# A post-norm attention-free block with top-2 experts: merged transfers, a reordered last norm, and half a reciprocal as a power on GpSimd

### What is the reference?

```python
V = X @ Wv;  K = exp(X @ Wk);  Q = sigmoid(X @ Wq)
O = cumsum(K * V, axis=1) / (cumsum(K, axis=1) + 1e-6) * Q      # along the tokens
x = layernorm(X + O @ Wc)
rw = softmax(x.mean(axis=1) @ Wr + br)                          # one routing for each batch
tk_w, tk_i = top_k(rw, 2);  tk_w = softmax(tk_w)
out = sum over the two experts of tk_w * (gelu(x @ W1[e] + b1[e]) @ W2[e] + b2[e])
y = layernorm(out + x) * gamma + beta
result = layernorm(x + y)
```

### Which lines change?

- The K weights and the transposed input stand in one array, so the K weights and batch 0's input come in one transfer of 192 KB. The V and Q weights go first on ScalarE's queue, W_c second.
- b2 is stored with W2, broadcast over the 128 partitions, and comes in the same transfer (320 KB where 256 KB and 64 KB came singly). Each batch has four expert transfers, not six.
- The expert index is read without a runtime bounds check.
- VectorE inverts the first half of batch 0's key sums; GpSimd makes the second half as a power of -1, between the K*V products of batches 0 and 1.
- The last batch's u and output swap buffers, and its operations on VectorE and ScalarE stand in another order; the third norms of batches 5 and 6 are split into tiles between the roots.

```diff
-            sp.dma_start(xt[:, 0:S], xt_d[:, 0:S]).then_inc(in_xt[0], 16)
-            sp.dma_start(wkvqc[:, D:3 * D], wkvqc_d[:, D:3 * D]).then_inc(in_vq, 16)
+            sp.dma_start(kx[:, 0:D + S], kx_d[:, 0:D + S]).then_inc(in_xt[0], 16)
             sp.dma_start(xt[:, S:2 * S], xt_d[:, S:2 * S]).then_inc(in_xt[1], 16)
...
-                    expert.append(sp.value_load(top_i[b % R][0:1, k:k + 1], min_val=0, max_val=E - 1))
+                    expert.append(nc.values_load(
+                        top_i[b % R][0:1, k:k + 1], engines=(ET.SP,), min_val=0, max_val=E - 1,
+                        skip_runtime_bounds_check_because="the index search over E columns gives 0 to E - 1"))
...
-                                 w2_d[bass.ds(e, 1), :, :].rearrange("e p n -> (e p) n")).then_inc(w2_in[s], 16)
-                    sp.dma_start(b2[s][:, :], b2_d[bass.ds(e, 1), :].partition_broadcast(128)
-                                 .rearrange("p e d -> p (e d)")).then_inc(b2_in[s], 16)
+                                 w2b_d[bass.ds(e, 1), :, :].rearrange("e p n -> (e p) n")).then_inc(w2_in[s], 16)
...
-            act.dma_start(wkvqc[:, 0:D], wkvqc_d[:, 0:D]).then_inc(in_k, 16)
-            act.dma_start(wkvqc[:, 3 * D:4 * D], wkvqc_d[:, 3 * D:4 * D]).then_inc(in_c, 16)
+            act.dma_start(wvqc[:, 0:2 * D], wvqc_d[:, 0:2 * D]).then_inc(in_vq, 16)
+            act.dma_start(wvqc[:, 2 * D:3 * D], wvqc_d[:, 2 * D:3 * D]).then_inc(in_c, 16)
...
+            def norm3_tile(b, t):
+                if t == 0:
+                    act.wait_ge(out_dma[b % 2], 16 * (b // 2))
+                    act.wait_ge(shift_ok[2], b + 1)
+                a = nc.scalar.activation(fin[b % 2][:, t, :], u[b % 2][:, t, :], ACT.Identity,
+                                         bias=shift[2][b % R][:, t:t + 1], scale=rstd[2][b % R][:, t:t + 1])
+                if t == NT - 1:
+                    a.then_inc(fin_ok, 1)
...
             load_sqrt()
-            norm3(5)
+            norm3_tile(5, 0)
             root_last(1, 0)
-            norm3(6)
+            norm3_tile(5, 1)
+            norm3_tile(6, 0)
+            root_last(2, 0)
             root_last(1, 1)
-            root_last(2, 0)
+            norm3_tile(6, 1)
             root_last(2, 1)
...
                 dve.wait_ge(k_sum_ok, b + 1)
-                nc.vector.reciprocal(k_inv[b % R][:, :], k_sum[b % R][:, :]).then_inc(k_inv_ok, 1)
+                n = S // 2 if b == 0 else S
+                nc.vector.reciprocal(k_inv[b % R][:, 0:n], k_sum[b % R][:, 0:n]).then_inc(k_inv_ok, 1)
...
                 dve.wait_ge(k_inv_ok, b + 1)
+                if b == 0:
+                    dve.wait_ge(k_inv_half_ok, 1)
...
             center_last(0)
             scale_eps_last(0)
             scale_last(0)
+            pair_stats_last(2, 0, u_last, u_last_ok[0])
             stats_place_last(1)
-            pair_stats_last(2, 0, u[(B - 1) % 2], u_last_ok[0])
             center_last(1)
-            scale_eps_last(1)
             scale_last(1)
             invert_root_last(2, 0)
-            pair_stats_last(2, 1, u[(B - 1) % 2], u_last_ok[1])
+            scale_eps_last(1)
+            pair_stats_last(2, 1, u_last, u_last_ok[1])
             finish_last(0)
             invert_root_last(2, 1)
             finish_last(1)
...
+            def invert_half():
+                pool.wait_ge(neg_one_ok, 1)
+                pool.wait_ge(k_sum_ok, 1)
+                nc.gpsimd.tensor_tensor(k_inv[0][:, S // 2:], k_sum[0][:, S // 2:], neg_one[:, :],
+                                        ALU.pow).then_inc(k_inv_half_ok, 1)
...
             k_times_v(0)
+            invert_half()
             k_times_v(1)
```

More of the change, by code:

```diff
@@ L9 @@
 AX = mybir.AxisListType
+ET = mybir.EngineType
 ATTN_EPS = 1e-6
@@ L13, with attention_free_moe_block @@
 TOP_K = 2
-def attention_free_moe_block(nc, xt_d, x_d, wkvqc_d, w1b_d, w2_d, b2_d, wr_d, rows_d, ident_d, out_d):
+def attention_free_moe_block(nc, kx_d, x_d, wvqc_d, w1b_d, w2b_d, wr_d, rows_d, ident_d, out_d):
     B, S, D = x_d.shape
     E = w1b_d.shape[0]
-    NF = w2_d.shape[2] // D
+    NF = w2b_d.shape[2] // D - 1
     F = NF * D
@@ L46, in sem @@
             return ctx.enter_context(nc.semaphore(name))
-        xt = sb("xt", [D, B * S])
+        kx = sb("kx", [D, D + B * S])
+        xt, xt_d = kx[:, D:D + B * S], kx_d[:, D:D + B * S]
         x_tok = sb("x_tok", [128, B * NT, D])
-        wkvqc = sb("wkvqc", [D, 4 * D])
+        wvqc = sb("wvqc", [D, 3 * D])
+        w_kvq = [kx[:, 0:D], wvqc[:, 0:D], wvqc[:, D:2 * D]]
         wc_half = sb("wc_half", [D, D])
@@ L62, in attention_free_moe_block @@
         neg_half = sb("neg_half", [128, NT])
+        neg_one = sb("neg_one", [128, S // 2])
         br_half = sb("br_half", [128, E])
@@ L98, in attention_free_moe_block @@
         w1b = [sb(f"w1b{s}", [D, F + NF]) for s in range(R * TOP_K)]
-        w2 = [sb(f"w2_{s}", [128, NF, D]) for s in range(R * TOP_K)]
-        b2 = [sb(f"b2_{s}", [128, D]) for s in range(R * TOP_K)]
+        w2 = [sb(f"w2_{s}", [128, NF + 1, D]) for s in range(R * TOP_K)]
+        b2 = [w2[s][:, NF, :] for s in range(R * TOP_K)]
         h_t = [sb(f"h_t{k}", [128, NF, S]) for k in range(TOP_K)]
@@ L119, in attention_free_moe_block @@
         last_stats = [[sb(f"last_stats{n}_{t}", [128, 2, 3]) for t in range(NT)] for n in range(3)]
+        u_last, fin_last = y[(B - 1) % 2], u[(B - 1) % 2]
         last_std = [[sb(f"last_std{n}_{t}", [128, 1]) for t in range(NT)] for n in range(3)]
@@ L139, in attention_free_moe_block @@
         last_out_ps = [out_ps[0][:, 0:D], h_ps[0][0][:, 0:D]]
-        in_k = sem("in_k")
         in_vq = sem("in_vq")
@@ L157, in attention_free_moe_block @@
         k_inv_ok = sem("k_inv_ok")
+        k_inv_half_ok = sem("k_inv_half_ok")
+        neg_one_ok = sem("neg_one_ok")
         kv_ok = sem("kv_ok")
@@ L194, in attention_free_moe_block @@
         w2_in = [sem(f"w2_in{s}") for s in range(R * TOP_K)]
-        b2_in = [sem(f"b2_in{s}") for s in range(R * TOP_K)]
         h_in_ps = [sem(f"h_in_ps{k}") for k in range(TOP_K)]
@@ L266, in store_last @@
                 sp.dma_start(out_d[B - 1, t * 128:(t + 1) * 128, :],
-                             fin[(B - 1) % 2][:, t, :]).then_inc(out_dma[(B - 1) % 2], 16)
+                             fin_last[:, t, :]).then_inc(out_dma[(B - 1) % 2], 16)
             fetch(0)
@@ L295, in project_first @@
                 pe.wait_ge(in_xt[b], 16)
-                pe.wait_ge(in_k if n == 0 else in_vq, 16)
+                pe.wait_ge(in_xt[0] if n == 0 else in_vq, 16)
                 if b == 1 and n == 2:
                     pe.wait_ge(q_tanh_ok, 1)
-                pe.matmul(first_kvq_ps[b][n], wkvqc[:, n * D:(n + 1) * D], xt[:, b * S:(b + 1) * S], start=True,
+                pe.matmul(first_kvq_ps[b][n], w_kvq[n], xt[:, b * S:(b + 1) * S], start=True,
                           stop=True).then_inc(ready, 1)
@@ L306, in project @@
                 pe.wait_ge(in_xt[pieces(GB * g) - 1], 16)
-                pe.matmul(kvq_ps[g % 2][n][:, :], wkvqc[:, n * D:(n + 1) * D], xt[:, g * GS:(g + 1) * GS],
+                pe.matmul(kvq_ps[g % 2][n][:, :], w_kvq[n], xt[:, g * GS:(g + 1) * GS],
                           start=True, stop=True).then_inc(ready, 1)
@@ L775, in halve_wc @@
                 dve.wait_ge(in_c, 16)
-                nc.vector.tensor_scalar(wc_half[:, :], wkvqc[:, 3 * D:4 * D], 0.5, None, ALU.mult).then_inc(wc_ok, 1)
+                nc.vector.tensor_scalar(wc_half[:, :], wvqc[:, 2 * D:3 * D], 0.5, None, ALU.mult).then_inc(wc_ok, 1)
             def add_x(b):
@@ L870, in weigh_b2 @@
                 for k in range(TOP_K):
-                    dve.wait_ge(b2_in[TOP_K * (b % R) + k], 16 * (b // R + 1))
+                    dve.wait_ge(w2_in[TOP_K * (b % R) + k], 16 * (b // R + 1))
                 dve.wait_ge(w_top_ok, b + 1)
@@ L904, in scale_w2_last @@
                 dve.wait_ge(w2_in[s], 16 * (b // R + 1))
-                nc.vector.tensor_scalar(w2[s][:, :, :], w2[s][:, :, :], w_top[b % R][:, k:k + 1], None,
+                nc.vector.tensor_scalar(w2[s][:, 0:NF, :], w2[s][:, 0:NF, :], w_top[b % R][:, k:k + 1], None,
                                         ALU.mult).then_inc(w2_scaled_ok[k], 1)
@@ L967, in scale_last @@
                 dve.wait_ge(last_std_ok[1][t], 1)
-                dve.wait_ge(fin_ok, b - 1)
-                nc.vector.scalar_tensor_tensor(out=u[b % 2][:, t, :], in0=x1_beta[b % R][:, t, :],
+                dve.wait_ge(z_ok, b - 1)
+                nc.vector.scalar_tensor_tensor(out=u_last[:, t, :], in0=x1_beta[b % R][:, t, :],
                                                scalar=last_std[1][t][:, :], in1=z[:, t, :], op0=ALU.mult,
@@ L977, in finish_last @@
                 dve.wait_ge(last_stats_ok[2][t], 1)
-                dve.wait_ge(out_dma[b % 2], 16 * (b // 2))
-                nc.vector.tensor_scalar(fin[b % 2][:, t, :], u[b % 2][:, t, :], last_stats[2][t][:, 0, 1:2],
```

(11 more changed lines are left out.)

### Where does the old version spend its time?

One profiled execution on the slowest core, in us unless ns is written; L12 is line 12 of the kernel. 1 busy time (PEld: TensorE's weight loads), 2 busy tenths in 40 slices (PEclk: granted clock), 3 DMA queues, 4 the chain that ended last, 5 costly groups with the idle time before them and its releaser, 6 DMA issues.

```text
span 87.1 us, 1986 instructions
## 1 busy us (share of the span) xinstructions
PE 80.9 (93%) x504; PEld 70.5 (81%) x504; DVE 71.9 (83%) x264; ACT 60.2 (69%) x161; POOL 43.6 (50%) x77
## 2 busy tenths in 40 slices
PE   6999998999999999999999999999999999999700
PEld 6976456548998889989999999899899999999600
DVE  1049999999999989999999999996596679289790
ACT  2334078896944796359858708986999994999840
POOL 0006024039325340896570544978658799877400
PEclk9999999999999999999999999999999999999995
DMA  1985990058248707798648717913874886220122
GB/s 29 227 285 153 207 271 5 0 173 297 73 86 215 241 13 147 249 265 245 189 104 196 251 18 197 281 63 63 205 247 105 213 255 190 60 60 8 53 67 60
DMA packets 12780, 13.22 MB, mean 152 GB/s; under 512 B 1248, under 2 KB 8288, under 8 KB 12768
## 3 DMA queue, kind: packets, MB, share of 16 engines
q1 hardware_dynamic: 12480, 12.96, 53.2%
q10 hardware_dynamic: 288, 0.13, 0.5%
HBM read 12.03 MB, written 1.05 MB: 150 GB/s over the span
## 4 chain that ended last, share of the span: by engine, by line
PE 67%; DVE 22%; issue 4%; ACT 1%; POOL 1%; DVEq 0%; POOLq 0%
PE bank L402 28%; PE bank L417 25%; DVE k_inv L753 6%; PE bank L441 4%; PE bank L322 4%; DVE kv_sum L757 3%; DVE k_sum L748 3%; PE bank L347 2%; PE bank L361 2%; DVE stats L788 1%; DVE kv_gate L764 1%; PE bank L299 1%; DVE o_t L771 1%; DVE res L782 1%; POOL rstd L1246 1%
## 5 line engine op out<-in xcount | busy, mean ns | idle before, releaser
L402 PE MATMUL bank<-x_t,w1b 128*128 128x256 f32 x128 | 31.6, 383 | 0.0
L1246 POOL TENSOR_TENSOR rstd<-var_eps,neg_half 128x2 f32<-128x2 f32 x22 | 17.6, 799 | 25.7 <-DVE var_eps L799 25.3
L417 PEld LDWEIGHTS bank<-w,h_t 128*128 128x128 f32 x224 | 26.7, 192 | 0.6
L417 PE MATMUL bank<-w,h_t 128*128 128x128 f32 x224 | 27.1, 276 | 0.0
L598 ACT ACTIVATE h_t<-bank,w1b 128x256 f32<-128x256 f32 x64 | 25.6, 474 | 0.9 <-PE bank L402 0.6
L402 PEld LDWEIGHTS bank<-x_t,w1b 128*128 128x128 f32 x128 | 22.6, 190 | 3.0 <-DMA w1b<-in_w1b 0.8
L753 DVE RECIPROCAL k_inv<-k_sum 128x256 f32<-128x256 f32 x8 | 14.0, 1747 | 0.1
L575 ACT ACTIVATE x<-res,shift,rstd 128x128 f32<-128x128 f32 x16 | 7.0, 486 | 5.8 <-POOL shift L1252 5.8
L1238 POOL TENSOR_TENSOR kv<-k_exp,v_sb 128x256 f32<-128x256 f32 x8 | 5.8, 725 | 6.8 <-ACT v_sb L563 6.1
L748 DVE TENSOR_TENSOR_SCAN k_sum<-ones,k_exp 128x256 f32<-128x256 f32 x8 | 5.4, 676 | 4.5 <-ACT k_exp L558 4.5
L307 PE MATMUL bank<-xt,wkvqc 128*128 128x512 f32 x18 | 8.9, 602 | 0.0
(11 more groups left out here) (77 smaller groups left out, 119.1 us busy)
## 6 DMA issues: line engine op xcount, KB each, us to landing
w1b<-in_w1b SPq DMA_DIRECT2D x16, 258.0 KB, 3.3
w<-in_w SPq DMA_DIRECT2D x16, 256.0 KB, 3.8
b<-in_b SPq DMA_DIRECT2D x16, 64.0 KB, 3.5
x_tok<-in_x SPq DMA_DIRECT2D x1, 896.0 KB, 8.4
out<-fin SPq DMA_DIRECT2D x7, 128.0 KB, 1.8
xt<-in_xt SPq DMA_DIRECT2D x3, 256.0 KB, 4.3
xt<-in_xt SPq DMA_DIRECT2D x2, 128.0 KB, 3.0
rows<-in_rows SPq DMA_DIRECT2D x1, 132.0 KB, 5.9
```

Of the source, the lines that this page charges most:

```text
L402: mm = pe.matmul(h_ps[k][half][:, (c % 2) * S:(c % 2 + 1) * S], w1b[s][:, c * D:(c + 1) * D], x1_t[b % R][:, :], start=True, stop=True)
L417: mm = pe.matmul(out_ps[k][:, t * D:(t + 1) * D], h_t[k][:, c, t * 128:(t + 1) * 128], w2[s][:, c, :], start=(c == 0), stop=(c == NF - 1))
L1246: nc.gpsimd.tensor_tensor(rstd[n][b % R][:, :], var_eps[n][b % R][:, :], neg_half[:, :], ALU.pow).then_inc(rstd_ok[n], 1)
```

### What were the times without the change?

| | |
|---|---|
| median of 3 runs | 88.77 us (88.66 to 89.19) |
| profiled execution | 88.92 us, its span 87.1 us |
| granted TensorE clock, mean | 0.988 |
| TensorE busy | 80.9 us, 93% |
| VectorE busy | 71.9 us, 83% |
| ScalarE busy | 60.2 us, 69% |
| GpSimd busy | 43.6 us, 50% |
| chain that ended last | TensorE 67%, VectorE 22%, issue 4% |

### What was expected?

TensorE was taken to bound the kernel from about 19 to 82 us. 88.77 - 0.7 (front) + 0.2 (power) + 0.1 (first transfer) - 0.1 (expert weights) - 0.3 (tail) = 87.97, predicted as 87.9 us, range 87.2 to 90.2.

### What happened to the run time?

Run time went up by 23.1%.

The kernel after takes 109.21 us (median of 6 runs, 108.42 to 109.89) against 88.72 us before (median of 6): ratio 1.2313, 95% interval 1.2278 to 1.2347. It is 20.5 us slower. The profiled execution took 108.89 us, its span 107.1 us.

What follows compares the result with a forecast made beforehand.

Steps and rivals of the forecast that it cites:

- The size of the power: GpSimd's 128x128 power in batch 0's inverse: about 2 us, ending near 9 us before the attend, costing 0.2 us.
- likeliest case: GpSimd's power on 128x128 takes about 2 us, started near 7 us, ahead of the attend at 9.78 us.
- bad case: Power at tens of nanoseconds a column takes 5 us; time about 90.4 us; slower by over 1% given 0.27.
- The path: Batch 0's attend and batch 1's kv product, queued behind the power on GpSimd, come 2 us late.
- The front: Batch 0's chain before TensorE's long stretch from about 19 us: starts earlier, a gain of 0.7 us.
- halved reciprocal: Batch 0's key-sum inverse: halving the 1.75 us reciprocal frees VectorE 0.87 us earlier.
- earlier K*V product: Batch 0's kv product on GpSimd: V weights in their queue's first transfer bring it some 0.3 us earlier.
- shorter wait for the router's sum: In the front, TensorE's wait of 0.39 us for the router's sum can close too.
- The tail: The part behind TensorE's long stretch, at the last u product: a gain of 0.3 us.
- small eps operation: In the tail, the last u product starts 0.29 us after its root, behind this operation, which the change moves.
- The first expert weights: Fewer transfers and the unasserted index make these weights come some 0.1 us earlier.
- the first transfer of 192 KB: At the kernel's start, the first transfer, now 192 KB in one piece, may take back 0.1 us.

### Why was the prediction wrong?

The main cause of the outcome is one instruction: GpSimd's power of -1 on 128x128 takes 20.79 us, where VectorE's reciprocal of the other half takes 0.94 us. It ends at 27.5 us, batch 0's attend waits 18.9 us for it, and every later product follows that attend. Taking only this power out of the changed kernel brings 109.2 us back to 88.5; putting only this power into the old kernel brings 88.7 us to 110.1 (one run).

Point by point:

- **The size of the power was the failed step.** The prediction put 128x128 at about 2 us in the likeliest case and at 5 us in its bad case, and said that the fixed part dominates the 128x2 form. Neither size had a row behind it. With three sizes measured (two of exponent -1, the smallest of -1/2) the time is a straight line: 0.700 us at 2 columns (median), 2.899 at 16, 20.79 at 128. That is 157 ns a column between the first two and 160 ns between the last two, with 0.38 us fixed, about half of the 128x2 form. The old profile could have given a bound: a power of 128x2 took 0.80 us and a product of the same shape 0.24 us, so, if the power's fixed part is no smaller than that whole product, up to 0.28 us a column, or 36 us at 128 columns. Nothing in the rows picked 2 us out of what lies between 0.8 and 36 us; the range to 90.2 us was far too narrow for what they held open, and left out even the bad case's own 90.4 us.
- **The path was right, and the size decided it.** The bad case named the mechanism: power late, attend late, TensorE late. A product in the power's place (which leaves the second half of the inverse out) took 0.45 us and gave 88.08 us, so the place, the split and the extra wait are harmless.
- **The front was forecast to gain 0.7 us, by the halved reciprocal, an earlier K*V product and a shorter wait for the router's sum.** All edits but the power, with the whole reciprocal on VectorE, gave 0.25 us in all (ratio 0.9972). In that trace the value copy came forward from 6.02 to 5.36 us, but GpSimd's K*V product then ran beside VectorE's scaling of W_c, which grew from 0.20 to 0.69 us; the scan of K*V, which had run beside batch 1's product, fell from 1.16 to 0.62 us. The two cancel, and TensorE's wait for the router's sum stayed at 0.39 us. With the halving and a product standing in for GpSimd's part it was 0.64 us in all, and the attend came 0.73 us nearer to the key sums. So with a cheap half on GpSimd the halving would have brought about what was hoped for; the other two steps brought little or nothing.
- **The tail was forecast to gain 0.3 us; it gains less than 0.1.** The prediction read the 0.29 us between the end of a root on ScalarE (83.09 us) and the product behind it (83.38 us) as time taken by a small eps operation. The product also needs VectorE's centered tile, which ended at 83.34 us. In the new order that tile ends at 103.21 us and the product starts at 103.35. Counted from the end of TensorE's last product, this product starts at 1.08 us before and 1.00 us after. From TensorE's last product to the end of the span it is 4.8 us before and 4.75 us after. The rows of that tile in the kernel before and in the kernel after:

```profile
83.01 0.33 DVE L959 SCALAR_TENSOR_TENSOR z<-bank,last_stats,rows 128x128 f32<-128x128 f32 x1
...
102.86 0.35 DVE L981 SCALAR_TENSOR_TENSOR z<-bank,last_stats,rows 128x128 f32<-128x128 f32 x1
```

- **The first expert weights were forecast to come 0.1 us earlier, and they do.** From the found index to the first W1 transfer it was 0.98 us before and 0.70 us with all edits but the power, where the index is read without its check. TensorE's first up product then starts 0.13 us sooner behind the products ahead of it. The 0.1 us set down against the first transfer of 192 KB did not show: it landed 2.9 us after its issue, those of 128 KB before took 3.0, and ScalarE's first exp starts at 4.45 to 5.10 us in the six traces with it, 5.16 and 5.21 in the two without.
- **Left out: what a long wait does to TensorE.** Through the wait the granted clock fell to its lower level, 1.2 GHz, and the 4.5 us of work behind it ran at a mean of 0.58: a 512-column product took 1.91 us, not 1.02. From the end of the attend to the first up product it took 10.47 us, 8.85 before. Keeping TensorE at work through the wait with 82 idle products made this 8.72 us and the whole 107.15 us. So 20.5 us are 18.3 us of a late attend and 1.6 us of a slow restart by the traces, the rest within the spread of the runs (108.4 to 109.9 us). The Trainium skill, "TensorE: Matmul & The Clock Gate", Part 1, has an idle TensorE go to half rate and sustained work bring it back; this case agrees, with a clock of 0.50 where 40 idle products left TensorE a pause of 10.1 us, and 1.00 where 82 left 0.49 us.

### What carries over to other kernels?

Moving part of an operation to an idle engine pays only if that engine's cost by the element is known at the size it is moved at; a tiny form of the same operation gives a bound (its time over its columns), and until a second size is measured the whole of that bound belongs in the range. Balance the split by it: with 16 columns of power the kernel took 89.42 us, with none 88.53. When a gap stands behind one releaser, look for the other operand that ends inside the gap before you count it as free. And when an operation moves to another time, look at what will run beside it on the engine that it disturbs.

### What did the runs show of the hardware?

- GpSimd's power costs 159 ns a column of 128 partitions, its product 2.1 ns (0.45 us at 128 columns, 0.725 at 256), VectorE's reciprocal 6.3 ns (0.94 and 1.75 us). The Trainium skill, "GPSIMD Engine Reference", section 3.1, gives 2.6 cycles an element for two-input arithmetic there; at its 1.2 GHz this is an estimate of 2.2 ns, and the product's row agrees. By the column the power is about 75 times the product.
- Work of GpSimd stretches some of VectorE's operations. Beside a product on GpSimd, VectorE's attend took 0.84 us for 0.42, the scan of K*V 1.16 or 0.92 for 0.62, the gate 0.69 for 0.43, the scaling of W_c 0.69 for 0.20; beside the gate, GpSimd's product itself took 1.07 us for 0.73. The attend and the scan agree with the Trainium skill, "GPSIMD Engine Reference", section 8, by which GpSimd shares its memory interfaces with VectorE and contends with instructions of VectorE that have two inputs or run in a mode with two ports. The scaling of W_c has one input, and no run here shows in what mode it ran.
- A long power does not hold VectorE throughout. In three traces (the power alone in the old kernel, and the two kernels with idle products) the scan started 0.08 us after the power did and took 0.93 us; in the kernel after it started 0.90 us into the power and took 0.62 us, its time alone. The gate took 0.42 to 0.43 us beside the power in all four. Why only its first part does so stays open.
- TensorE's products of ones took 0.476 us each at the start of the kernel (seven in 3.33 us) and 0.227 us each later, though the profile shows a granted clock of 1.00 in both stretches. To fill a wait, size filler by the later rate.
